# Layer 2's difference rings: edge joints copied by ScalarE, one instruction per difference, mean rows in another buffer

### What is the reference?

```python
h = (x @ W).reshape(G, Jn, H, C)
e = leaky_relu(es[:, src] + ed[:, dst], 0.2)          # src, dst: joints i-1, i, i+1
w = exp(e - m[:, dst]); alpha = w / den[:, dst]
out = zeros.at[:, dst].add(alpha[..., None] * h[:, src])
x = gelu(layer_norm(out + bias + x @ R) * g + b)
```

### What was edited?

The ring `HS` gets a fourth part of one joint behind its three chunks. When ScalarE takes chunk 3, 6, 9 or 12 into the ring's first part, it copies the first 128 columns of the bank a second time into that joint, before it counts `d_sb`. So VectorE finds the joint behind the third part in place, and writes the differences of every chunk but the last with one instruction of 512 columns.

The joint in front of an even chunk is no longer computed by VectorE. In pass n = 2, 4, ..., 12 ScalarE waits for the differences of chunk n-1 (`df_ok`, a new semaphore that VectorE increments after each chunk's differences, and on which it waits itself where it waited on its own link before), copies the last joint of the odd half of `DH` into the joint in front, and counts `px_ok`. VectorE waits for `px_ok` ahead of its product of an even chunk.

`MB[1]`, whose place the fourth part of `HS` takes, moves into `HN`, and `HN` is allocated earlier.

```diff
-        HS = R[:, r_hs:r_hs + 3 * NCOL]
+        HS = R[:, r_hs:r_hs + 3 * NCOL + P]
...
+        HN = sb("HN", [P, 4, P])
...
-                                        R[:, r_hs + 3 * NCOL:r_hs + 3 * NCOL + NCOL // 2])]
+                                        HN.rearrange("p t d -> p (t d)")[:, 0:NCOL // 2])]
...
     take_d (ScalarE):
-                    A_(HS[:, c % 3 * NCOL:c % 3 * NCOL + cols], bD[:, 0:cols], ACT.Copy).then_inc(d_sb, 1)
+                    last = A_(HS[:, c % 3 * NCOL:c % 3 * NCOL + cols], bD[:, 0:cols], ACT.Copy)
+                    if c % 3 == 0 and c:
+                        last = A_(HS[:, 3 * NCOL:3 * NCOL + P], bD[:, 0:P], ACT.Copy)
+                    last.then_inc(d_sb, 1)
...
     graph_layer (ScalarE), between take_d(n + 1) and square(n - 3):
+                    if l == 2 and n % 2 == 0 and 2 <= n <= NCH - 1:
+                        act.wait_ge(df_ok, s * NCH + n)
+                        o = P + NCOL
+                        A_(DH[:, 0:P], DH[:, o + NCOL - P:o + NCOL], ACT.Copy).then_inc(px_ok, 1)
...
     joint_differences (VectorE):
-                    x = (h + NCOL) % (3 * NCOL)
-                    if n % 2:
-                        TT(DH[:, 0:P], HS[:, x:x + P], HS[:, h + cols - P:h + cols], ALU.subtract)
-                    if x:
-                        last = TT(DH[:, o:o + cols], HS[:, h + P:h + P + cols], HS[:, h:h + cols], ALU.subtract)
-                    else:
-                        TT(DH[:, o + cols - P:o + cols], HS[:, 0:P], HS[:, h + cols - P:h + cols], ALU.subtract)
-                        last = TT(DH[:, o:o + cols - P], HS[:, h + P:h + cols], HS[:, h:h + cols - P], ALU.subtract)
-                link(last)
+                    last = TT(DH[:, o:o + cols], HS[:, h + P:h + P + cols], HS[:, h:h + cols], ALU.subtract)
+                last.then_inc(df_ok, 1)
+                dve.wait_ge(df_ok, s * NCH + n + 1)
...
     neighbours (VectorE), layer 2:
+                    elif n % 2 == 0:
+                        dve.wait_ge(px_ok, s * (NCH // 2) + n // 2)
```

More of the change, by code:

```diff
@@ L245, in build @@
         spare = sb("spare", [P, 3])
-        HN = sb("HN", [P, 4, P])
         Ho = sb("Ho", [P, 4, P])
@@ L349, in build @@
         d_ps = sem("d_ps")
+        df_ok = sem("df_ok")
+        px_ok = sem("px_ok")
         d_sb = sem("d_sb")
```

### What did one profiled run look like?

One profiled execution on the slowest core, in us unless ns is written; L12 is line 12 of the kernel. 1 busy time (PEld: TensorE's weight loads), 2 busy tenths in 40 slices (PEclk: granted clock), 3 DMA queues, 4 the chain that ended last, 5 costly groups with the idle time before them and its releaser, 6 DMA issues.

```text
span 4304.0 us, 61949 instructions
## 1 busy us (share of the span) xinstructions
PE 3816.6 (89%) x22762; PEld 1767.0 (41%) x22762; DVE 3451.0 (80%) x6559; ACT 2351.6 (55%) x3833; POOL 1507.9 (35%) x1513
## 2 busy tenths in 40 slices
PE   4888889898988989889898989989899898988988
PEld 2232344334434344353433434343354343434345
DVE  3878878788787888878788787888878788787872
ACT  2545556465655646556465665646556455664643
POOL 2624315252342524315243341624315243242410
PEclk8898999999999999999999999999999999999999
DMA  2000000000000000000000000000000000000000
GB/s 96 1 4 1 1 6 1 4 3 2 5 1 4 3 4 3 1 6 1 4 3 2 5 1 4 3 4 3 1 6 1 4 3 2 5 1 4 4 2 6
DMA packets 22816, 22.97 MB, mean 5 GB/s; under 512 B 3378, under 2 KB 21818, under 8 KB 22122
## 3 DMA queue, kind: packets, MB, share of 16 engines
q1 hardware_dynamic: 22506, 18.93, 1.4%
HBM read 14.72 MB, written 4.19 MB: 4 GB/s over the span
## 4 chain that ended last, share of the span: by engine, by line
PE 46%; DVE 35%; ACT 10%; issue 7%; POOL 1%; DVEq 0%; SPq 0%; DMA 0%; ACTq 0%; POOLq 0%
DVE R L2099 8%; PE bank L906 7%; PE bank L1043 6%; PE bank L1052 5%; PE bank L768 4%; DVE X L2106 4%; PE bank L840 3%; ACT X L1413 2%; DVE X L2138 2%; DVE R L1831 2%; PE bank L780 2%; PE bank L923 2%; PE bank L909 2%; PE bank L829 2%; DVE R L2073 2%
## 5 line engine op out<-in xcount | busy, mean ns | idle before, releaser
L580 POOL TENSOR_TENSOR X<-X,R 128x512 f32<-128x512 f32 (+1 forms) x624 | 787.4, 1262 | 819.8 <-DVE X L2106 815.8
L2099 DVE TENSOR_TENSOR R<-bank,R 128x1024 f32<-128x1024 f32 (+1 forms) x624 | 738.8, 1184 | 74.5 <-PE bank L923 2.1
L2138 DVE TENSOR_TENSOR X<-X,bank 128x1024 f32<-128x1024 f32 (+2 forms) x432 | 484.7, 1138 | 250.6 <-PE bank L808 125.1
L1413 ACT ACTIVATE X<-X,c_vec 128x1024 f32<-128x1024 f32 (+2 forms) x432 | 498.2, 1173 | 218.3 <-DVE X L2138 215.2
L1043 PE MATMUL bank<-XT,c_w 128*128 128x512 f32 x1024 | 524.1, 627 | 15.4 <-DVE Ho L2281 7.8
L1052 PEld LDWEIGHTS bank<-c_w,SQ 128*128 128x128 f32 x4096 | 489.2, 192 | 90.8 <-issue 84.0
L1052 PE MATMUL bank<-c_w,SQ 128*128 128x128 f32 x4096 | 513.0, 278 | 0.0
L906 PE MATMUL bank<-R,c_W 64*128 64x512 f32 (+1 forms) x832 | 464.7, 639 | 34.1 <-ACT R L1456 18.8
L2106 DVE SCALAR_TENSOR_TENSOR X<-bank,bgc,R 128x512 f32<-128x512 f32 (+1 forms) x624 | 455.9, 731 | 28.4 <-PE bank L960 6.2
L1539 ACT ACTIVATE SQ<-bank,c_vec 128x512 f32<-128x512 f32 x512 | 346.4, 686 | 225.6 <-PE bank L1043 175.2
L944 PE MATMUL bank<-X,WR 64*128 64x512 f32 (+1 forms) x832 | 463.7, 638 | 2.8 <-DVE Ho L2281 2.8
(11 more groups left out here) (288 smaller groups left out, 6250.0 us busy)
## 6 DMA issues: line engine op xcount, KB each, us to landing
c_w<-in_w SPq DMA_DIRECT2D x2, 2048.0 KB
out<-Ho SPq DMA_DIRECT2D x32, 128.0 KB, 1.9
c_fpW<-in_fpW SPq DMA_DIRECT2D x1, 3200.0 KB
X<-in_x SPq DMA_DIRECT2D x34, 75.0 KB, 2.0
X<-in_txt SPq DMA_DIRECT2D x32, 64.0 KB, 1.9
X<-in_sel SPq DMA_DIRECT2D x1, 600.0 KB
X<-in_sel SPq DMA_DIRECT2D x1, 300.0 KB
X<-in_raw SPq DMA_DIRECT2D x1, 256.0 KB
```

The lines of the kernel that those rows point to most:

```text
L580: TT(dst, dst, TQ[:, k % 3, 0:cols], ALU.subtract).then_inc(zs_ok, 1)
L1413: A_(dst, dst, ACT.Gelu, bias=v(f"b{l}"), scale=v(f"g{l}")).then_inc(x_ok, 1)
L2099: TT(TQ[:, k % 3:4:3 - k % 3, 0:cols], bR[k % 2][:, :, 0:cols], both, ALU.mult).then_inc(t_ok, 1)
L2138: TT(dst, dst, b, ALU.mult).then_inc(u_ok, 1)
```

### What were the times without the change?

| | |
|---|---|
| median of three runs | 4304.7 us (4301.35 to 4305.9) |
| the profiled execution | 4305.8 us |
| span of its core, first to last instruction | 4304.0 us |
| busy: TensorE, VectorE, ScalarE, GpSimd | 3816.6, 3451.0, 2351.6, 1507.9 us |
| granted TensorE clock, mean | 0.974 |

### What happened to the run time?

New time over old: 0.9944, so faster.

The changed kernel takes 4281.03 us (median of 5 runs, 4279.79 to 4283.59), the kernel before beside it 4305.9 us (5 runs, 4301.35 to 4306.59). The ratio is 0.9944, with an interval of 0.9933 to 0.9955: 24.9 us less, where 4280 and 24.6 were forecast. The profiled execution took 4279.79 us, its span is 4277.9, and the mean granted clock of TensorE is 0.974 as before.

What follows compares the result with a forecast made beforehand. VectorE was taken to bound layer 2 from chunk 1 on. Savings of 1.26 and 0.28, together 1.54 us per step, 24.6 over 16 steps, took the profiled 4305.8 to 4281.2, so a median of 4280; range 4275 to 4293.

Steps and rivals of the forecast that it cites:

- Layer 2 at VectorE's pace: Layer 2 from chunk 1 on: VectorE sets the pace, so a microsecond taken off it there comes off the step.
- Six instructions of 128 columns, 0.20 to 0.21 us each: VectorE in layer 2: removing six L2071 per step saves their start-to-start cost, 1.26 us per step.
- the fourth rival: VectorE's removed instructions in layer 2: whole durations are saved, 2.34 us per step, 37 us in all, 4267; chance 0.03.
- Whole differences instead of pairs, 0.07 us each: VectorE, differences of chunks 2, 5, 8, 11: one instruction of 0.73 us replaces a pair of 0.80, 0.28 us per step.
- The wait for the front copy: 0: VectorE's px_ok wait before even chunks' products: copy hidden by 1.6 us of cover, cost 0, upper end 12.5 us.
- The first rival: Layer 2, part is lost: new waits cost their upper end (4292.6), or TensorE holds chunks 1 to 3 (4288); chance 0.12.
- The layer's start: Start of layer 2: TensorE might hold it, so savings of chunks 1 to 3, 7.8 us, would give nothing: 4288.
- The second copies in time by 0.06 us: ScalarE's second copy at chunk 3, ahead of d_sb: ready 0.06 us before VectorE's difference of chunk 2; cost 0.
- The third rival: Differences of chunks 2, 5, 8, 11: second copies make d_sb late, 0.98 us per step slower, 4320; chance 0.05.
- ScalarE's 160 instructions and pass 12 hidden: ScalarE in layer 2: 24 to 101 us more work fits its idle time; pass 12's wait before chunk 9's square is hidden.
- the second rival: TensorE becomes the bound, or experts' fixed work behind the layer takes up the shift: 4300 to 4308; chance 0.07.

Runs made afterwards that it cites:

- the two kernels that came out 14 us above and 6 us below their expectations: Whole differences alone, without front copies and px_ok waits, against the changed kernel: 4314.97 us; TensorE's product for chunk 2 put earlier, against the changed kernel: 4264.15 us.

### Why was the prediction right, step by step?

- *Layer 2 at VectorE's pace.* Shown: what VectorE lost, the layer lost (1.21, 0.27 and 1.49 us), and what VectorE waited for late copies, the layer gained in length (1.86).
- *Six instructions of 128 columns, 0.20 to 0.21 us each.* 0.202 each; the term of 1.26 us measured 1.21. Taking the spacing and not the duration of 0.29 decided the size: by whole durations, the fourth rival, these six alone would have given 1.75 us. The Trainium skill, "VectorE: DVE Perf Modes", puts an exception to the rule behind that rival in the same section, "The DRAIN you can't avoid": a next operation that is not held starts earlier. The prediction left the exception out, so its sentence that by the rule nothing here would overlap goes too far. The runs agree with the exception: the next instruction starts 0.20 us into a duration of 0.29.
- *Whole differences instead of pairs, 0.07 us each.* 0.068; the term of 0.28 measured 0.27. The sum of both, 1.54, measured 1.49, and the 16 layers together 23.0 us instead of 24.6 (not 16 x 1.49 = 23.8, mostly since in two of them a product starts after 0.49 instead of 0.13 us, for a reason that no run here shows). The rest of the measured 24.9 lies in parts of the span that the change doesn't touch, where the kernels of this study differ by as much for reasons that were not looked into: the first layer 2 starts between 234.6 and 241.4 us in them. So the layers missed the forecast by 1.6 us, and that the total came within 0.3 of it is luck.
- *The wait for the front copy: 0.* The copy took 0.31 us, near the lower bound of 0.27, and the cover was 1.61 us, as forecast; 1.59 of it were not used. The gap between combination and product is 0.13 us in the median before and after, for even chunks, which have the new wait, as for odd ones, and 416 further satisfied waits cost nothing measurable. The first rival's upper end of 0.13 us per wait falls with that.
- *The layer's start.* The first rival's other half, that TensorE holds chunks 1 to 3, falls too: the savings there came, 0.46 us of the 0.49 (from the difference of chunk 1 to the product of chunk 3 it is 9.08 us before, 1533.42 to 1542.50, and 8.62 after, 1524.16 to 1532.78). What TensorE does hold is the 0.68 us ahead of the difference of chunk 1, before and after, and it was worth its 0.64 us per step once taken away.
- *The second copies in time by 0.06 us.* Counted as in the prediction, with 0.10 us from ScalarE's end to VectorE's start, the slack is 0.07 us (1526.87 + 0.10 to 1527.04), and 0.2 us in the whole span were lost to it. The third rival had no place to bite.
- *ScalarE's 160 instructions and pass 12 hidden.* 31.4 us more busy time, within the 24 to 101 given, and but for the 0.2 above no wait of VectorE for it.
- *No change*, the second rival, falls with 33.05 us of TensorE's work in a stretch of 36.20, and the work behind the layer didn't take the shift up: the stretches sum to 3255.8 us, 1.0 more than before.

What the prediction lacked is the scale of what it could not see: a shift of TensorE's clock moves a step by 1.5, 3 or 4.8 us (215.0 against 216.5, 218 and 219.8), as much as the change itself. That the sums of before and after differ by only 1.0 us there was luck as much as reason, as the two kernels that came out 14 us above and 6 us below their expectations show.

### What carries over to other kernels?

Price an instruction that goes from a busy engine by the spacing from its start to the next start, not by its duration, and only where the engine has no idle time in that stretch. Moving a small piece to an idle engine is free as long as its result comes within the work that already stands between producer and consumer; count that cover by the order of the program. Before judging a saving of a per cent, split the span into the stretch that was changed and the rest, because the clock of TensorE can give or take as much in the rest.

### What did the hardware show that was not expected?

- Where all else is equal, the same instructions between two layers take 215.0, 216.5, 218 or 219.8 us, and the granted clock is 1.00 throughout only in the shortest (the row of 2077.98 to 2293.01). The drops that cost time stand behind TensorE's idle time of 2.62 us at the layer's end, behind the 0.65 us ahead of the key norms, and once those are filled behind 0.46 us. One drop behind the layer costs some 1.5 us: in the kernel with the earlier product nearly every stretch has just that one, and takes 216.5.
- With the earlier product of chunk 2, filling two of these places had no effect, since the drop then came at another gap of TensorE, of 0.46 us; fillers ahead of that as well brought 22.8 us (4265.48 to 4242.68). Matmuls that nobody needs made the kernel faster.
- 416 satisfied waits on VectorE changed nothing that can be measured: the layer takes 40.07 us with and without them, and the medians differ by 0.45 us, where two measurements of the kernel before differ by 2.5 (4308.38 and 4305.9).
